# A recurrent kernel of two layers: the next chunk's seeds in other steps, o's weights held stationary, and products of zeros

**Profile.** The page is one execution under the profiler, slowest core; times in us unless marked ns, Lnnn a source line. Parts: engine busy times, 40 slices in busy tenths (PEclk is TensorE's granted clock), DMA queues, the critical chain, the costliest instruction groups (busy, mean ns, idle before and its releaser), DMA issues.

```text
span 2118.3 us, 258504 instructions
## 1 busy us (share of the span) xinstructions
PE 1608.3 (76%) x113228; PEld 1430.8 (68%) x113228; DVE 1774.0 (84%) x10524; ACT 744.5 (35%) x5122; POOL 559.4 (26%) x2575
## 2 busy tenths in 40 slices
PE   6777777777777777777777777777777777777776
PEld 5666666666666666666666666666666666666665
DVE  5888888888888888888888888888888888888886
ACT  2333333333333333333333333333333333333332
POOL 2222222222222222222222222222222222222222
PEclk7999999999999999999999999999999999999998
DMA  2000000000000000000000000000000000000000
GB/s 74 3 3 3 3 3 3 4 3 3 3 3 3 3 3 3 3 3 4 3 3 3 3 3 3 3 3 3 3 4 3 3 3 3 3 3 3 3 3 4
DMA packets 56722, 10.25 MB, mean 5 GB/s; under 512 B 55712, under 2 KB 55840, under 8 KB 56448
## 3 DMA queue, kind: packets, MB, share of 16 engines
q1 hardware_dynamic: 56160, 9.46, 2.4%
q10 hardware_dynamic: 544, 0.53, 0.1%
HBM read 7.87 MB, written 2.10 MB: 5 GB/s over the span
## 4 chain that ended last, share of the span: by engine, by line
DVE 70%; ACT 15%; issue 12%; PE 2%; DVEq 1%; DMA 0%; ACTq 0%; POOLq 0%; POOL 0%
DVE ft_ps L259 13%; DVE ot L272 10%; DVE rec L242 10%; DVE ft_ps L266 9%; DVE u L248 8%; ACT scan_add L339 6%; DVE c_half L284 5%; ACT tf L336 5%; DVE unit_ps L259 4%; DVE h_pad L278 3%; DVE spikes L251 3%; ACT scan_mul L342 3%; DVE scan_add L262 2%; DVE wy L237 1%; ACT ft_ps L347 1%
## 5 line engine op out<-in xcount | busy, mean ns | idle before, releaser
L172 PE MATMUL f_ps<-wh_sb,h_pad 128*16 128x64 f32 x16384 | 430.2, 223 | 492.0 <-DVE h_pad L278 488.6
L172 PEld LDWEIGHTS f_ps<-wh_sb,h_pad 128*16 128x16 f32 x16384 | 251.0, 96 | 660.1 <-DVE h_pad L278 656.4
L336 ACT ACTIVATE tf<-ft_ps 128x4 f32<-128x4 f32 x1024 | 178.2, 174 | 1224.8 <-DVE ft_ps L259 1224.8
L351 POOL TENSOR_TENSOR decay<-u,a_unit 128x4 f32<-128x4 f32 x1024 | 205.5, 201 | 1254.6 <-DVE u L248 1239.6
L182 PE MATMUL g_ps<-h_pad,wh_sb 128*32 128x2 f32 x32768 | 465.8, 173 | 1.1 <-issue 1.1
L172 PE MATMUL o_ps<-wh_sb,h_pad 128*16 128x64 f32 x16384 | 457.8, 222 | 0.9 <-issue 0.9
L172 PE MATMUL rec_ps<-v_sb,spikes 128*2 128x64 f32 x16416 | 451.3, 220 | 6.4 <-DVE spikes L251 6.4
L182 PEld LDWEIGHTS g_ps<-h_pad,wh_sb 128*32 128x32 f32 x32768 | 431.8, 112 | 3.6 <-issue 3.6
L172 PE MATMUL i_ps<-wh_sb,h_pad 128*16 128x64 f32 x16384 | 420.5, 220 | 2.2 <-issue 2.2
L259 DVE STREAM_TRANSPOSE ft_ps<-f_ps 128x64 f32<-128x64 f32 x1024 | 271.8, 265 | 48.7 <-PE f_ps L172 48.0
L172 PEld LDWEIGHTS rec_ps<-v_sb,spikes 128*2 128x2 f32 x16416 | 299.6, 85 | 8.7 <-DVE spikes L251 8.7
(11 more groups left out here) (79 smaller groups left out, 1737.8 us busy)
## 6 DMA issues: line engine op xcount, KB each, us to landing
x_seed<-x SPq DMA_DIRECT2D x128, 16.0 KB, 1.6
x_res<-x SPq DMA_DIRECT2D x128, 16.0 KB, 1.6
out<-out_unit SPq DMA_DIRECT2D x128, 16.0 KB, 1.4
wx_sb<-wx SPq DMA_DIRECT2D x1, 1024.0 KB, 6.5
wh_sb<-wh SPq DMA_DIRECT2D x1, 1024.0 KB, 8.6
bias_sb<-bias ACTq DMA_DIRECT2D x1, 384.0 KB, 4.2
wt_sb<-wt SPq DMA_DIRECT2D x1, 256.0 KB, 8.7
v_sb<-v SPq DMA_DIRECT2D x1, 256.0 KB, 9.3
```

The source lines that it names most:

```text
L172: last = nc.tensor.matmul(ps[C * j:C * j + rows, 0:HB], left(k), w[:, k, lo:lo + HB], start=start and k == 0, stop=k == HALVES - 1, skip_g ...
L336: nc.scalar.activation(by_half(tf[:, :]), batch_rows(ft_ps), ACT.Tanh, scale=0.5).then_inc(forget_parts, 1)
L351: nc.gpsimd.tensor_tensor(decay[:, :], u[:, :], a_unit[:, :], ALU.mult).then_inc(decay_ready, 1)
```

**Timings so far.**

| what | value |
|---|---|
| median of 3 runs | 2121.4 us (2120.6 to 2122.27) |
| the profiled execution's own time, and its span in the trace | 2120.12 us, 2118.3 us |
| busy, share of the span | VectorE 84%, TensorE 76%, ScalarE 35%, GpSimd 26% |
| granted TensorE clock, mean share of full speed | 0.987 |
| chain of work that ended last, by engine | VectorE 70%, ScalarE 15%, issue 12%, TensorE 2% |
| idle of TensorE ahead of f's products, ended by VectorE's h | 488.6 us in 1024 steps |
| idle of VectorE ahead of f's transposes, ended by f's products | 48.0 us in 1024 steps |
| transpose of o on VectorE, mean of one | 250 ns, 1024 times |
| tanh of o by rows (128x64) on ScalarE, mean of one | 211 ns, 1024 times |
| products of one gate's seeds, from `x` and from the bias | 16 + 4 matrix instructions for f, i and o each, 32 + 8 for g, once a chunk |

**Computes.**

```python
def lstm_step(h, c, xw_t):                # xw = x @ Wx + b, for all steps
    a = xw_t + h @ Wh                     # (2, 1024)
    i, f, o = (sigmoid(a[:, n*256:(n+1)*256]) for n in (0, 1, 2))
    g = tanh(a[:, 768:])
    c = f * c + i * g
    return o * tanh(c), c
x = x + scan(lstm_step, h0=cond, c0=0)
def spike_step(u, s, wx_t):               # wx = x @ W.T, for all steps
    u = a * (u - s) + (1 - a) * (wx_t + s @ Vz)
    return u, (u > 1.0)
x = x + scan(spike_step, u0=cond, s0=cond)
```

**Patch.** The seeds of the next chunk are no longer made at the end of step 7. TensorE multiplies one gate's seeds in each of the steps 2, 3, 4 and 6, behind that step's spiking product, into a bank of their own, as rows for all four gates. ScalarE copies f's and i's out of it at the start of steps 3 and 4; VectorE transposes g's and o's in steps 5 and 7, between the scan and h. After its last tanh of step 7 ScalarE writes the four into the gates' banks, and the products of the next step 0 wait for that. The product for the spiking layer's input shares the bank, and its transpose moves from behind h in step 0 to the place between scan and h in step 1. For o the weights become stationary too (64 columns at a time, the two columns of the state move), so that o comes out by unit: its transpose is gone, and its tanh takes 128x4 elements. In steps 1, 5 and 7 TensorE multiplies a 128x512 tile of zeros ahead of the spiking product, into that product's bank, and some more during the start. The loops of VectorE and ScalarE hold 6 and 4 chunks a turn instead of one; TensorE's loop begins at step 0 and not at step 7; GpSimd's drive for step 0 stands behind two other operations; ScalarE halves half of the recurrent weights at the start, VectorE the other half.

```diff
 
-F, I, O, G = (g * HID for g in range(GATES))
-ORDER = [1, 0, 2, 3]
...
 
-EARLY = 2
-
-G_COLS = 32
-WARM_UPS, WARM_COLS = 24, 512
+EARLY = 1
+
+G_COLS, O_COLS = 32, 64
+
+WARM_UPS, WARM_SEEDS, WARM_COLS = 24, 6, 512
+
+SEED_F, SEED_I, SEED_G, SEED_O, PRODUCT_Y = 2, 3, 4, 6, 0
+
+DVE_CHUNKS, ACT_CHUNKS = 6, 4
...
-        def product_g(right, w, cols):
+        def product_unit(ps, right, w, gate, width, cols):
             for m in range(HALVES):
                 for k in range(HALVES):
-                    for at in range(0, 128, G_COLS):
-                        lo = G + 128 * m + at
-                        last = nc.tensor.matmul(g_ps[at:at + G_COLS, m, cols], w[:, k, lo:lo + G_COLS], right(k),
+                    for at in range(0, 128, width):
+                        lo = gate + 128 * m + at
+                        last = nc.tensor.matmul(ps[at:at + width, m, cols], w[:, k, lo:lo + width], right(k),
                                                 start=False, stop=k == HALVES - 1, skip_group_check=True)
             return last
 
...
+        def pe_next_seeds(pe, s, t0, first=False):
+
+
+            def multiply(gate, signal):
+                def columns(a, j):
+
+                    if gate in (F, I):
+                        return a[:, gate + HB * j:gate + HB * (j + 1)]
+                    return a[:, gate:gate + HID].rearrange("p (k n) -> p k n", k=HALVES)[:, :, C * j:C * (j + 1)]
+
+                for j in range(GROUPS):
+                    nc.tensor.matmul(seed_ps[C * j:C * j + ROWS, 0:HB], ones_bf[:, :], columns(bias_bf, j),
+                                     start=True, stop=False, skip_group_check=True)
+                for k in range(HALVES):
+                    for j in range(GROUPS):
+                        last = nc.tensor.matmul(seed_ps[C * j:C * j + ROWS, 0:HB], x_seed[:, k, :],
+                                                columns(wx_sb[:, k], j), start=False, stop=k == HALVES - 1,
+                                                skip_group_check=True)
+                last.then_inc(signal, STEPS)
+
+            if s == SEED_F:
+                pe.wait_ge(x_in, 2 * t0 + 32)
+                if not first:
+                    pe.wait_ge(wy_ready, t0)
+                multiply(F, f_multiplied)
+            if s == SEED_I:
+                pe.wait_ge(f_kept, t0 + STEPS)
+                multiply(I, i_multiplied)
+            if s == SEED_G:
+                pe.wait_ge(i_kept, t0 + STEPS)
+                multiply(G, g_multiplied)
+            if s == SEED_O:
+                pe.wait_ge(g_turned, t0 + STEPS)
+                multiply(O, seeded)
+
+        def pe_zeros(n):
+            for i in range(n):
+                nc.tensor.matmul(rec_ps[0:C, :], idle_bf[:, 0:C], idle_bf[:, :], start=True, stop=True,
+                                 skip_group_check=True)
+
+        def pe_y(pe, t0):
+            pe.wait_ge(y_ready, t0)
+            pe.wait_ge(o_turned, t0)
+            product(seed_ps, ROWS, lambda k: y_new[:, k, :], wt_sb, True).then_inc(wy_summed, STEPS)
+
+        def pe_rec(pe, s, vv, zeros=0):
 
             pe.wait_ge(s_ready, vv + 1 + EARLY)
+            pe_zeros(zeros)
             product(rec_ps, BATCH, lambda k: spikes[:, k, (s - 2) % STEPS, :], v_sb, True).then_inc(rec_summed, 1)
 
...
+        def pe_lstm(pe, t0, s, halved=False):
+
+            t, at = t0 + s, BATCH * s
+            pe.wait_ge(h_ready, t + 1)
+            for ps, gate, summed, ready, n, was_set in ((f_ps, F, f_summed, fg_halved, 1, f_set),
+                                                        (i_ps, I, i_summed, io_halved, 1, i_set)):
+                if halved:
+                    pe.wait_ge(ready, n)
+                elif s == 0:
+                    pe.wait_ge(was_set, t0)
+                product(ps, ROWS, lambda k: h_left(s, k, at), wh_sb, False, gate).then_inc(summed, 1)
+            for ps, gate, width, summed, ready, n, was_set in (
+                    (g_ps, G, G_COLS, g_summed, fg_halved, 2, g_set),
+                    (o_ps, O, O_COLS, o_summed, io_halved, 2, o_set)):
+                if halved:
+                    pe.wait_ge(ready, n)
+                elif s == 0:
+                    pe.wait_ge(was_set, t0)
+                product_unit(ps, lambda k: h_of(s)[:, k, :], wh_sb, gate, width,
+                             slice(at, at + BATCH)).then_inc(summed, 1)
 
...
+        def dve_turn(dve, unit, multiplied, turned, count):
+            dve.wait_ge(multiplied, count)
+            nc.vector.transpose(unit[:, :, :].rearrange("p k r -> p (k r)"),
+                                seed_ps[:, 0:HALVES * C]).then_inc(turned, STEPS)
+
...
+        def dve_lstm(dve, s, t0, spiking):
+            t = t0 + s
...
                 dve.wait_ge(summed, t + 1)
                 nc.vector.transpose(unit, ps[:, 0:HB]).then_inc(ready, 1)
+            if spiking and s == 0:
...
 
             dve.wait_ge(forget_parts, 2 * (t + 1))
             nc.vector.scalar_tensor_tensor(out=scan_add[:, :, 2], in0=tf[:, :], scalar=1.0, in1=c_half[:, :],
...
+                dve_wy(dve, t0)
+            if s == SEED_G + 1:
+                dve_turn(dve, g_next, g_multiplied, g_turned, t0 + STEPS)
+            if s == SEED_O + 1:
+                dve_turn(dve, o_next, seeded, o_turned, t0 + 2 * STEPS)
             dve.wait_ge(o_ready, t + 1)
-            nc.vector.transpose(ot[:, :], o_rows).then_inc(h_parts, 1)
-            if spiking and s == 0:
-
-                dve.wait_ge(y_ready, t)
-            dve.wait_ge(h_parts, 2 * (t + 1))
+            dve.wait_ge(tanh_ready, t + 1)
 
             nc.vector.scalar_tensor_tensor(out=h_of((s + 1) % STEPS), in0=gate_o, scalar=1.0,
                                            in1=by_half(c_tanh), op0=ALU.add, op1=ALU.mult).then_inc(h_ready, 1)
...
+
+                for step, multiplied, kept_in, kept in ((SEED_F, f_multiplied, f_next, f_kept),
+                                                        (SEED_I, i_multiplied, i_next, i_kept)):
+                    if s == step + 1:
+                        act.wait_ge(multiplied, t0 + STEPS)
+                        nc.scalar.activation(kept_in[:, :], seed_ps[:, 0:HB], ACT.Copy).then_inc(kept, STEPS)
                 act.wait_ge(ft_ready, t + 1)
                 nc.scalar.activation(by_half(tf[:, :]), batch_rows(ft_ps),
                                      ACT.Tanh, scale=0.5).then_inc(forget_parts, 1)
@@ -342,13 +420,26 @@
                 nc.scalar.activation(by_half(scan_mul[:, :, 2]), g_ps[:, :, BATCH * s:BATCH * (s + 1)],
                                      ACT.Tanh).then_inc(scan_parts, 1)
                 act.wait_ge(o_summed, t + 1)
-                nc.scalar.activation(o_rows, o_ps[:, 0:HB], ACT.Tanh, scale=0.5).then_inc(o_ready, 1)
+                nc.scalar.activation(by_half(to[:, :]), o_ps[:, :, BATCH * s:BATCH * (s + 1)], ACT.Tanh,
+                                     scale=0.5).then_inc(o_ready, 1)
                 act.wait_ge(c_ready, t + 1)
-                nc.scalar.activation(c_tanh, scan[:, :, 2], ACT.Tanh, scale=0.5).then_inc(h_parts, 1)
-
-        def pool_drive(pool, slot, vv):
+                nc.scalar.activation(c_tanh, scan[:, :, 2], ACT.Tanh, scale=0.5).then_inc(tanh_ready, 1)
+
+            act.wait_ge(f_kept, t0 + STEPS)
+            nc.scalar.activation(f_ps[:, 0:HB], f_next[:, :], ACT.Copy).then_inc(f_set, STEPS)
+            act.wait_ge(i_kept, t0 + STEPS)
+            nc.scalar.activation(i_ps[:, 0:HB], i_next[:, :], ACT.Copy).then_inc(i_set, STEPS)
+            act.wait_ge(g_turned, t0 + STEPS)
+            nc.scalar.activation(g_ps, g_next[:, :, 0:ROWS], ACT.Copy).then_inc(g_set, STEPS)
+            act.wait_ge(o_turned, t0 + STEPS)
+            act.wait_ge(o_ready, t0 + STEPS)
+            nc.scalar.activation(o_ps, o_next[:, :, 0:ROWS], ACT.Copy).then_inc(o_set, STEPS)
+
+        def pool_decay(pool, vv):
             pool.wait_ge(u_ready, vv + 1)
             nc.gpsimd.tensor_tensor(decay[:, :], u[:, :], a_unit[:, :], ALU.mult).then_inc(decay_ready, 1)
+
+        def pool_drive(pool, slot, vv):
             if slot == 0:
                 pool.wait_ge(wy_ready, vv + STEPS)
...
+            with chunk_loop(mybir.EngineType.DVE, 2 * STEPS, DVE_CHUNKS) as t0:
+                for n in range(DVE_CHUNKS):
+                    dve_chunk(dve, True, True, True, t0 + STEPS * n)
             dve_chunk(dve, False, True, True, TIME)
...
+                    pe_lstm(pe, t0, s)
+                    pe_rec(pe, s, t0 + s - LAG, 0 if s in (SEED_F, SEED_I, SEED_G, SEED_O, PRODUCT_Y) else 1)
+                    if s == PRODUCT_Y:
+                        pe_y(pe, t0)
+                    pe_next_seeds(pe, s, t0)
+            for s in range(LAG):
+                pe_rec(pe, s, TIME + s - LAG)
+                if s == PRODUCT_Y:
+                    pe_y(pe, TIME)
 
```

More of the change, by code:

```diff
@@ L17 @@
 GATES = 4
-F, I, O, G = (g * HID for g in range(GATES))
-ORDER = [1, 0, 2, 3]
+F, I, G, O = (g * HID for g in range(GATES))
```

(134 more changed lines are left out.)

13 lines of the change are left out of this document (4 added, 9 removed).

**Predicted.** The prediction took one loop through VectorE and ScalarE to bound the kernel; 128 times 0.50 us (64 us) plus 1024 times 0.04 us (41 us) off 2121 us gave 2016 us, predicted as 2018 us, range 1990 to 2055 us.

**Effect.** Run time went up by 54.9%.

The kernel takes 3285.6 us (median of 4 runs, 3284.5 to 3286.8) against 2121.0 us before: 1.549 times as long, with a 95% interval of 1.546 to 1.552. The profiled execution's span is 3283.9 us, its mean granted clock 0.502, where it was 0.987 before.

The account below looks back on a forecast made before the run.

Parts of the forecast that it names:

- TensorE isn't on that path: In ordinary steps one loop through VectorE and ScalarE sets the time; TensorE idles 488.6 us ahead of f's products, off it.
- The way to the other side: Clock falls in long stretches, f's products come late, 0.25 us more a step, ending near 2270 us; chance of slower 0.09.
- The first term: Step 0: its f products no longer stand behind the seeds; 0.40 of its 0.47 us extra go.
- The second: Step 1: the transpose that lengthened it by 0.10 us moves into the time in which c's tanh runs.
- The third term: Each step: without o's transpose, h starts some 0.04 us earlier, 41 us over 1024 steps.
- The longer loops: Loops of VectorE and ScalarE with more chunks a turn may give a little; no size was stated.

**Why the prediction was wrong.**

**The main cause.** With o's weights held stationary 64 columns at a time, o's product takes 0.96 us of a 3.20 us step, and TensorE's granted clock stays at 0.50 from 16 us to the end. At that clock TensorE's work of one step fills the step without a gap, and it is now the chain that ended last: 99% of it. With o by rows again and everything else of the change kept, the clock was 0.993 and the kernel took 2164.3 us. With o's part alone put into the kernel before, it took 2956.5 us at a clock of 0.646; there the run of seeds at each chunk's end still raised the clock for a while.

**"TensorE isn't on that path."** This is the step that failed. The forecast took TensorE's idle 488.6 us ahead of f's products as room for whatever the change puts there, and gave o's new product no price at all. At full clock the time from o's product to the next one grew from 0.23 us (1009.33 to 1009.56 in the trace before) to 0.57 us; the second figure is from the changed kernel with 24 products of zeros in a row in each chunk, which kept the clock up. Then o's tanh, and c's tanh behind it on ScalarE, wait for the product, so h does. Even at full clock ordinary steps took 2.08 us in that run instead of 1.95. Without its runs of zeros (7.0 instead of 2.08 us, 127 times) its 2842.8 us leave an estimate of about 2220 us, slower than before. What makes the 64 columns dear: o starts 0.38 us after g there, where it started 0.28 us after g before, and its 16 matrix instructions take 0.57 us where the 32 of the narrower tiles take 0.33.
**The way to the other side.** The forecast named the right event, the clock falling with o's two moving columns, but its price was 0.25 us a step, for late products of f alone, and the chance that it gave to any slower outcome was 0.09. The step grew by 1.2 us, because TensorE's products took up to 1.9 times as long (f's 0.43 instead of 0.23 us, i's 0.42 instead of 0.22) and came onto the path, o's included. It also put the fall down to the moving columns, and they alone don't do it: with 32 stationary columns two columns move too, and the clock was 0.976 (half of the spiking layer's product was left out there). Part of the warning was in the trace before: in its first chunk, after a fall, the clock stayed low until the run of seeds at the chunk's end (from 35.8 us; the clock rose at 37.5 us), and steps at the low clock took 2.69 us (f at 17.64 and at 20.33 us). The change takes that run away. With o by rows the clock nevertheless rose for good within 57 us; in the changed kernel, with o 64 wide, it never did. The Trainium skill, TensorE: Matmul & The Clock Gate, What's actually happening, has the low level as the resting state that activity must release. The trace agrees in that nothing brought the clock back here, and adds that records without a gap were not enough to bring it back. What in the 64-wide product keeps it down isn't settled by these runs.

**The seeds.** The first term, 0.40 us of step 0, held: with o by rows most steps 0 took 2.02 us, as ordinary steps did, where it was 2.42 beside 1.95. The second, step 1's extra 0.10 us, held in part: step 1 mostly took 2.06 us with o by rows and 1.98 us, like the other steps, with 32 columns. What the forecast left out is the price of the new work: with o by rows the transpose of g's seeds lengthens step 5 to 2.15 us, and together with the 0.07 us of the ordinary steps and the longer loops (both below) a chunk took 16.55 us instead of 16.17.

**h and o's transpose.** The third term, 0.04 us a step, did not come. The forecast took h to wait for the transpose that ended at 1010.30; but c's tanh ended at 1010.26 and h started 0.07 us later, and with the transpose gone h starts 0.10 us after the tanh (1528.86 to 1528.96 with 32 columns, and about as much with 64). This suggests that the tanh's hand-over to VectorE was already the bound. In the run with o by rows it was 0.15 us (tanh from 1601.47 for 0.16, h at 1601.78), about the 0.07 us by which its steps were longer than before. That the waits ahead of h, one more there, cost this is likely but was not run by itself.

**The longer loops.** The forecast had them give a little; what is seen is what they cost. Once in six chunks VectorE waits 0.61 us at the end of a turn, 13 us in all by the sum of such waits. With 32 columns one step 1 and one step 4 of each turn were also longer, by 0.20 and 0.37 us, which makes an estimate of 1.2 us a turn, or some 26 us. An instruction queue that moved 0.03 MB before moves 1.05 MB in 128 packets, about six for each of VectorE's 21 turns. In the changed kernel most of this is hidden behind TensorE.

**What to carry to other kernels.**

An engine that idles is not free room until the new work on it has a price and a place in the order: here a product that got fewer columns to move took 2.5 times as long, and a tanh in ScalarE's order waited for it. When small products share TensorE, a tile width that no neighbour has wants a run of its own first. Look at the granted clock first in any trace: at 0.50 TensorE's products here took 1.7 to 1.9 times as long. Count a loop's instructions before unrolling or splitting tiles.

**What the runs showed of the hardware that was not expected.**

The clock can stay at 0.50 for 3,250 us while TensorE's records leave almost no gap, and 23 more products of zeros once a chunk brought its mean from 0.502 to 0.987 and the kernel from 3285.6 to 2842.8 us. Splitting o's product into 32 columns added 128 pairs of matrix instructions to TensorE's loop; it then fetched 18.86 MB of instructions instead of 0.25 MB, and the kernel took 4387.2 us, at a clock of 0.503. With 64 pairs more than the changed kernel it fetched 0.26 MB.
